# First stage of a decoder kernel: the input loaded in two pieces, its row statistics taken in two parts

## The chip, the core and the metric

The kernel runs on one core of a Trainium2 chip. TensorE (PE) multiplies matrices and transposes, VectorE (DVE) and ScalarE (ACT) work elementwise, GpSimd (POOL) helps, and SyncE (SP) issues the DMA transfers. The metric is the time of one execution on the device in microseconds (us); lower is better.

## The reference

Six layers on an input of 8 batches of 256 tokens by 256 features, all float32, each adding its result to the input. Only the first one matters for the change: a layer norm over the features and causal attention with 16 heads of 64.

```
x = x + L0_attn(layernorm(x), Wq, Wk, Wv, bq, bk, bv, Wo, bo)
  layernorm: (x - mean) / sqrt(var + 1e-05), over the features of one token
  q, k, v = einsum('bse,hed->bhsd', x, W) + b          for each of Wq, Wk, Wv
  scores  = q k^T / 8, masked to the lower triangle; softmax; out = attn v; out @ Wo + bo
```

Behind it stand a cross attention, a quantised feed-forward layer, a second attention, a cluster attention and a mixture of experts.

## The kernel before

Everything lies in on-chip memory once it is loaded. `x` is [128 partitions, 16 tiles, 256 features]: a tile is 128 tokens, a batch is two tiles (`TT` = 2, `NT` = 16, `B` = 8). Each engine runs a program of its own, written by hand in five stages; `next_stage` is a barrier at which all four compute engines meet. Semaphores order the work inside a stage, and every engine executes its instructions strictly in the order in which they are written.

SP issues all first loads at once, in a fixed order: `x` (2 MB) as one transfer, then the query, key and value weights `wq`, `wk`, `wv` (1 MB each), six small ones (biases and two scalars, counted together by the semaphore `loaded["small"]`), the output weights, and what later stages need.

DVE waits for `x`, takes the row statistics of all 16 tiles (`bn_stats`, one instruction for a tile), meets the others at the first barrier, makes three small reductions of a constant, waits for the six small loads, and turns the statistics into means and variances (`aggregate`: 16 `bn_aggr`). ACT takes the square root of the 16 variances (`root`), then loads its function table for the exponential. DVE inverts the roots and normalises batch 0.

The float32 products are made of two parts: each weight `w` and each activation is split into a rounded part (`hi`, by ACT) and a rest (`lo`, by DVE), and one product is three matmuls, hi x hi, hi x lo and lo x hi. `first_parts("qk")` on ACT makes `wq_hi` and `wk_hi`, `second_parts("qk")` on DVE makes `wq_lo` and `wk_lo`; each of them is one instruction over 128x2048.

The attention runs as `body(-1)`, `body(0)`, a loop over batches 1 to 6, `body(7)`, `body(8)`. A body has 16 slots, one for each head, and `a0.plan` puts the jobs into the slots. `body(-1)` only prepares batch 0: in slot 3 the normalised input is made, in slot 6 PE transposes it (job `xT`) and ACT and DVE split it into `xn_hi` and `xn_lo`; in slots 9, 11, 13 and 15 PE makes the query and key tiles t0 to t3 (a tile is two heads; jobs alternate between two PSUM banks, 6 and 7). What reads a job's bank and splits its result is called its *keep*: ACT writes `q_hi` and `k_hi`, then DVE writes `q_lo_heads` and `k_lo_heads`. The keeps of t0, t1 and t2 stand one slot behind their jobs, that of t3 in its own slot. The next job in a bank waits for the keep of the one before. Between `body(-1)` and `body(0)`, `batches` calls a function `early`: ACT makes `wv_hi` and `wo_hi` there, DVE `wv_lo` and `wo_lo`. `body(0)` starts with the row maxima (`rowmax`) of the first scores on DVE; ACT's exponentials follow, and PE cannot go on without them.

PE waits in front of its whole stage for `wq_lo` and `wk_lo` (`pe.wait_ge(w_lo, 2)`), ahead of the transposes too.

Of the kernel before, what the change touches and what calls it, by code (L numbers as in the profile page):

```python
# [33 lines left out]
B, S, D = 8, 256, 256  # L34
# [3 lines left out]
H = 16  # L38
# [216 lines left out]
def build_in(nc, A, out, ctx):  # L255
# [3 lines left out]
    def sem(name):  # L259
        return ctx.enter_context(nc.semaphore(name))  # L260
# [184 lines left out]
    tile_banks = bank[5:8]  # L445

    stage_done = sem("stage_done")
    loaded = {n: sem(f"loaded_{n}") for n in ("x", "ctx", "wq", "wk", "wv", "wo", "narrow0", "narrow1", "ffn", "expert", "small", "c_tok0", "c_tok")}
    stored = [sem(f"stored{u}") for u in range(2)]
    waited = sem("waited")  # L450
    consts, const_fill = sem("consts"), sem("const_fill")
    ln_var, ln_std = sem("ln_var"), sem("ln_std")
    w_hi, w_lo, w_turned, w_kept = sem("w_hi"), sem("w_lo"), sem("w_turned"), sem("w_kept")
    w_dequant = sem("w_dequant")
    peak_local, peak_global, scales = sem("peak_local"), sem("peak_global"), sem("scales")
# [75 lines left out]
    def _(pe):  # L531
# [19 lines left out]
        def attention(s, a, w, causal, cross):  # L551
# [3 lines left out]
            def job(b, name, half=None):  # L555
# [21 lines left out]
                elif name[0] == "v":  # L577
                    if cross:
                        pe.wait_ge(s.src, b + 1)
                    tokens = slice(int(name[1]) * P, (int(name[1]) + 1) * P)  # L580
                    if causal:
                        pe.wait_ge(w_lo, 3)
                        heads = slice(int(name[2]) * 512, (int(name[2]) + 1) * 512)
                        last = product(to[:], of_chunk(a.src_parts, tokens), of_chunk((w.v_hi, w.v_lo), heads))
                    else:
                        last = product(to[:, 0:D], of_chunk(a.src_parts, tokens), of_chunk(a.wv_parts, slice(0, D)))
                else:
                    pe.wait_ge(s.kept[a.at["xT"][0]], a.nth_for(of, "xT")[1])
                    cols, all_tokens = slice(int(name[1]) * P, (int(name[1]) + 1) * P), slice(0, S)
                    if half != 1:  # L590
                        last = product(to[:, 0:S], of_chunk((w.q_hi, w.q_lo), cols), of_chunk(a.xn_parts, all_tokens))
                    if half != 0:
                        if cross:
                            pe.wait_ge(s.src, of + 1)
                        last = product(to[:, S:2 * S], of_chunk((w.k_hi, w.k_lo), cols), of_chunk(a.src_parts, all_tokens))
# [212 lines left out]
                            job(name, of)  # L808

        next_stage(pe, 1)  # L810
        pe.wait_ge(w_lo, 2)
        attention(s0, a0, w0, True, False)
        next_stage(pe, 2)
        pe.wait_ge(loaded["narrow0"], 16 * 4)
# [197 lines left out]
    def _(act):  # L1012
# [17 lines left out]
        def attention(s, a, w, causal, cross, stage):  # L1030
# [55 lines left out]
                    for name in a.kept_at_once(b, slot):  # L1086
                        job(b, name)

            root(stage, ACT.Exp)
            if causal:  # L1090
                first_parts("qk")
                act.wait_ge(loaded["small"], 16 * N_SMALL)
                act.activation(bq[:], bq[:], ACT.Copy, scale=SCALE0)
                act.activation(sim_neg[:, 0:1], sim_ab[:, 0:1], ACT.Copy, scale=-1.0)
                act.activation(sim_neg[:, 1:2], sim_ab[:, 1:2], ACT.Copy, scale=-1.0, bias=math.log(ONE))
                act.activation(sim_half[:], sim_ab[:], ACT.Copy, scale=0.5)
            else:

                for to, frm, by in ((w.q_hi, w.q, SCALE1), (w.k_hi, w.k, 1.0), (a.wv_parts[0], w.v, 1.0)):
                    act.activation(to[:], frm[:], ACT.Copy, scale=by).then_inc(s.w_hi, 1)  # L1100
            batches(act, body, lambda: first_parts("vo") if causal else None)

        def narrow_attention(s, a, w, stage):
            def exponential(g):
# [202 lines left out]
    def _(dve):  # L1307
# [45 lines left out]
            dve.drain()  # L1353
            dve.tensor_tensor(wt, wt, w_peak[:].unsqueeze(2).to_broadcast(list(wt.shape)), ALU.mult)

        dve.wait_ge(loaded["x"], 16)
        with dve.Fori(0, B) as b:
            row_stats(b, written_here=False)

        def second_parts(names):  # L1360

# [10 lines left out]
        def attention(s, a, w, causal, cross, stage):  # L1372
# [36 lines left out]
            def body(b):  # L1409
                prev, now, after = around(b)  # L1410
                for slot in SLOTS:
# [20 lines left out]
                    if slot == 3 and after:  # L1432
# [3 lines left out]
                        normalise(a.xn, b + 1).then_inc(s.xn, 1)  # L1436
                        if not now and causal:
                            second_parts("qk")
                        elif not now:
                            narrow_weights()  # L1440
                    h, n = head(b, slot, OUT)
# [7 lines left out]
                        aggregate(range(NT - TT))  # L1449
                    for name in a.kept_in(b, slot):  # L1450
                        job(b, name)
                    if causal and slot == a.job_slot("o") and not isinstance(b, int):
                        dve.wait_ge(loaded["ffn"], 16 * 3)
                        dequant(b - 1)
# [6 lines left out]
                dve.tensor_tensor(w.k_lo[:], w.k[:], w.k_hi[:], ALU.subtract)  # L1461
                dve.tensor_tensor(a.wv_parts[1][:], w.v[:], a.wv_parts[0][:], ALU.subtract).then_inc(s.w_lo, 1)

            variances(stage, LAST_TILES if stage == 2 else range(NT))
            if not causal:
                dve.memset(a.v[:], 0.0)
            inverse_std(stage)
            if causal:
                batches(dve, body, lambda: second_parts("vo"))
            else:  # L1470
                batches(dve, body)

        def scale_of(n, k, tiles, steps=None):

# [119 lines left out]
        for rows, lo, hi in ((top_rows, 0, HD1), (lo_rows, HD1, PAD), (one_rows, HD1, HD1 + 2)):  # L1594
            dve.tensor_reduce(rows[:], ident[:].rearrange("p (g r) -> p g r", r=PAD)[:, :, lo:hi], mybir.AxisListType.XY, ALU.add,
                              negate=rows is lo_rows)
        dve.wait_ge(loaded["small"], 16 * N_SMALL)
        attention(s0, a0, w0, True, False, 1)
        next_stage(dve, 2)
        narrow_attention(s1, a1, w1, True, 2)  # L1600
# [421 lines left out]
    def _(sp):  # L2022
        def load(to, name, group):
            sp.dma_start(to[:], A[name]).then_inc(loaded[group], 16)

        load(x, "x", "x")
        for n in "qkv":
            load(raw0[n], f"w{n}", f"w{n}")
        for to, name in ((bq, "bq"), (bk, "bk"), (bv, "bv"), (bo0, "bo0"), (bo1, "bo1"), (sim_ab, "sim_ab")):
            load(to, name, "small")  # L2030
        load(raw_o, "wo", "wo")
        for n in ("gate", "up", "down"):
            load(nat[n], n, "ffn")
# [72 lines left out]
```

## Time and profile before

| | |
|---|---|
| median of three runs | 1260.76 us (1259.72 to 1261.25) |
| the profiled execution | 1259.78 us, of which 1257.9 us is the span from the first to the last instruction |
| PE busy | 1057.6 us, 84% of the span |
| DVE busy | 906.9 us, 72% |
| ACT busy | 717.9 us, 57% |
| POOL busy | 203.8 us, 16% |
| mean granted TensorE clock | 0.94 of full speed |

Busy shares are averages over five stages. The change touches the stretch before PE's first product and the first few tiles behind it, so that stretch is what has to be read.

### The profile page before, as it was taken

The page shows a single profiled execution, that of the slowest core. Times are in us where ns is not written, and L with a number is a line of the kernel's source. Part 1 is how long each engine was busy: PE and PEld are TensorE (multiplying, and loading weights), DVE is VectorE, ACT ScalarE, POOL GpSimd, SP SyncE. Part 2 cuts the span into 40 slices and gives each one's busy share as a digit, 9 for nine tenths or more (in the row PEclk, how much of TensorE's full clock was granted, in tenths as well). Part 3 has the DMA queues.
Part 4 walks back from the last instruction along what each step waited for, and adds up shares of the span by engine and source line. Part 5 has one row for each costly group of instructions (what it writes and reads, how often), then busy time and mean ns, then how long its engine had stood idle before and what let it go on. Part 6 is the DMA issues. An engine that isn't in the chain of part 4 may idle for free.

```text
span 1257.9 us, 26301 instructions
## 1 busy us (share of the span) xinstructions
PE 1057.6 (84%) x9380; PEld 843.8 (67%) x9380; DVE 906.9 (72%) x2225; ACT 717.9 (57%) x1557; POOL 203.8 (16%) x353
## 2 busy tenths in 40 slices
PE   0899999999998589999779930958999986689897
PEld 0788878888886467777544410857777754588787
DVE  4687787787776478888554688447888864687866
ACT  2585585576575255656453867314665652457656
POOL 1000000000000144444100220003333312300100
PEclk9999999999999799999979975979999996899999
DMA  8000000000001100000000000010000001000000
GB/s 334 2 2 1 1 0 0 0 0 0 0 1 64 55 2 2 2 2 2 1 1 0 1 0 0 0 67 1 2 3 2 2 1 67 1 9 10 17 9 27
DMA packets 6441, 21.70 MB, mean 17 GB/s; under 512 B 1488, under 2 KB 3792, under 8 KB 5328
## 3 DMA queue, kind: packets, MB, share of 16 engines
q1 hardware_dynamic: 6352, 20.48, 4.3%
q8 instruction: 59, 0.97, 0.3%
q14 instruction: 30, 0.25, 0.1%
HBM read 18.38 MB, written 2.10 MB: 16 GB/s over the span
## 4 chain that ended last, share of the span: by engine, by line
PE 57%; DVE 20%; issue 12%; ACT 6%; DVEq 3%; DMA 1%; SPq 0%; POOL 0%; ACTq 0%; POOLq 0%
PE bank L539 24%; PE duo L728 7%; PE bank L753 5%; PE duo L618 4%; PE duo L860 3%; DVE rowmax L1417 3%; PE bank L664 2%; PE bank L785 2%; PE bank L780 2%; PE bank L548 2%; DVE peaks L1500 1%; DVE p L1430 1%; PE bank L643 1%; DVE gate L1655 1%; DVE acc L1823 1%
## 5 line engine op out<-in xcount | busy, mean ns | idle before, releaser
L1500 DVE TENSOR_REDUCE peaks<-duo 128x4 f32<-128x1024 f32 x128 | 156.5, 1222 | 53.1 <-PE duo L728 49.7
L1083 ACT ACTIVATE p<-duo,rowmax 128x128 f32<-128x128 f32 (+1 forms) x256 | 106.3, 425 | 111.9 <-DVE rowmax L1417 110.9
L1108 ACT ACTIVATE pT<-duo 128x1024 f32<-128x1024 f32 x128 | 131.4, 1026 | 35.7 <-PE duo L734 26.3
L1417 DVE TENSOR_REDUCE rowmax<-duo 128x1 f32<-128x128 f32 (+1 forms) x256 | 78.9, 351 | 42.4 <-PE duo L618 42.2
L728 PE MATMUL duo<-hi,q 32*128 32x256 f32 x512 | 80.1, 329 | 9.7 <-DVE q_shift L1518 6.4
L860 PE MATMUL duo<-downT_w,up 128*128 128x256 f32 x192 | 43.8, 393 | 51.7 <-DVE up L1684 51.7
L734 PE MATMUL duo<-q,hi 32*128 32x256 f32 x512 | 80.1, 330 | 3.1 <-ACT pT L1108 3.1
L860 PEld LDWEIGHTS duo<-downT_w,up 128*128 128x128 f32 x192 | 37.9, 198 | 58.0 <-DVE up L1684 52.5
L1936 POOL TENSOR_SCALAR q_shift<-hi,top_rows 128x256 fp32r<-128x256 f32 x64 | 59.0, 922 | 108.7 <-ACT hi L1115 108.2
L728 PEld LDWEIGHTS duo<-hi,q 32*128 32x128 f32 x512 | 48.5, 184 | 37.7 <-issue 19.6
L1430 DVE TENSOR_SCALAR p<-p,rowinv 128x128 f32<-128x128 f32 (+1 forms) x256 | 70.4, 318 | 4.6
L548 PE MATMUL bank<-ident,wide_xn 128*128 128x128 f32 x160 | 27.3, 302 | 54.0 <-DVE wk_lo L1370 26.9
L1115 ACT ACTIVATE hi<-bank 128x512 fp32r<-128x512 f32 x64 | 38.4, 599 | 58.4 <-PE bank L539 58.4
L753 PE MATMUL bank<-pT,v 128*32 128x256 f32 x1024 | 68.5, 385 | 0.0
L728 PE MATMUL duo<-k_ones,q_shift 32*128 32x256 f32 x512 | 66.6, 276 | 0.0
L734 PE MATMUL duo<-q_shift,k_ones 32*128 32x256 f32 x512 | 66.3, 276 | 0.0
L1603 DVE TENSOR_REDUCE peak<-gate (+2 forms) x60 | 47.2, 789 | 25.6 <-ACT gate L1173 25.6
L1177 ACT ACTIVATE expertT_w<-gate,inv 128x512 int16 (+4 forms) x44 | 43.5, 996 | 36.3 <-DVE up L1684 18.1
L664 PE MATMUL bank<-pT,v 128*64 128x256 f32 (+1 forms) x512 | 55.7, 338 | 8.2 <-DVE mix_lo L1445 7.7
L1271 ACT ACTIVATE hidden<-bank,expert_b 128x256 f32<-128x256 f32 x128 | 51.8, 477 | 17.3 <-PE bank L539 16.9
L1133 ACT ACTIVATE weighed<-bank 128x256 f32<-128x256 f32 x64 | 24.6, 385 | 64.1 <-PE bank L753 64.1
L1901 POOL TENSOR_TENSOR x<-x,bo 128x512 f32 (+1 forms) x8 | 10.3, 1287 | 313.8 <-DVE wide_xn L1320 313.8
(295 smaller groups left out, 3338.1 us busy)
## 6 DMA issues: line engine op xcount, KB each, us to landing
x<-in_x SPq DMA_DIRECT2D x1, 2048.0 KB, 8.1
ctxT<-in_ctxT SPq DMA_DIRECT2D x1, 2048.0 KB, 8.1
expertT_w<-in_expertT SPq DMA_DIRECT2D x1, 2048.0 KB, 8.3
out<-y SPq DMA_DIRECT2D x8, 256.0 KB, 2.1
c_tok<-in_c_tok SPq DMA_DIRECT2D x1, 1792.0 KB, 7.8
wq<-in_wq SPq DMA_DIRECT2D x1, 1024.0 KB, 10.0
wk<-in_wk SPq DMA_DIRECT2D x1, 1024.0 KB, 12.0
wv<-in_wv SPq DMA_DIRECT2D x1, 1024.0 KB, 14.1
```

The costliest lines, as they stand in the source:

```text
L539: last = pe.matmul(to, stationary[i](c), moving[j](c), start=(i, j, c) == (0, 0, 0), stop=(i, j) == PARTS[-1] and c == chunks - 1)
L664: last = pe.matmul(bank[5][g * rows:(g + 1) * rows, q0:S], a.v[:, kt, i, :], a.pT[:, i % a.ring, kt * S:(kt + 1) * S - q0], start=part == ...
L728: scored = pe.matmul(duo[0][:, to], (a.q, a.q_shift)[part][r, t, at], (a.hi[:, :, 1], a.k_ones)[part][r, t, :], start=part == 0, stop=part ...
L734: turned = pe.matmul(duo[1][:, to], (a.hi[:, :, 1], a.k_ones)[part][r, t, at], (a.q, a.q_shift)[part][r, t, :], start=part == 0, stop=part ...
L753: last = pe.matmul(bank[4][i * PAD:(i + 1) * PAD, 0:S], a.v[b % 2][:, kt, 4 * m + i, :], a.pT[:, (2 * n + i // 2) % 4, (i % 2 * TT + kt) * ...
L860: last = pe.matmul(bank[u][:, tt * D:(tt + 1) * D], o_stage[u][:, m, tt * P:(tt + 1) * P], downT_w[:, m, :], start=m == 0, stop=m == FT - 1)
L1083: last = act.activation(a.p[:, h % a.p_ring, col:col + nk], bank[SCORES_IN[h]][:, col:col + nk], ACT.Exp, bias=rowmax[:, h, qt:qt + 1], ac ...
L1108: act.activation(a.pT[:, g % 4, :], duo[1][:], ACT.Exp).then_inc(s.exp, 1)
L1417: last = dve.tensor_reduce(rowmax[:, h, qt:qt + 1], bank[SCORES_IN[h]][:, col:col + nk], AX, ALU.max, negate=True)
L1430: last = dve.tensor_scalar(at, at, rowinv[:, last_h, qt:qt + 1], None, ALU.mult)
L1500: dve.tensor_reduce(a.peaks[:, g // 2 % 2, g % 2 * 2:g % 2 * 2 + 2, :].rearrange("p i q -> p (i q)"), duo[0][:].rearrange("p (q k) -> p q ...
L1936: pool.tensor_scalar(a.q_shift[:, t, :], a.hi[:, t, 0, :], top_rows[:], None, ALU.mult)
```

## The change

Loads: `x` comes in two transfers. The two tiles of batch 0 (256 KB) go first, with a semaphore of their own (`x0`); then `wq`, `wk` and the six small ones; then the other 14 tiles (1792 KB), then `wv` and the rest as before.

Statistics: DVE waits for the first piece only and takes the statistics of two tiles ahead of the barrier. Behind the barrier it aggregates those two, without a wait for the small loads, and ACT takes two square roots; the table for the square root stays loaded. The other 14 tiles are taken two at a time, at the ends of slots 9 to 15 of `body(-1)`, so between the keeps of t0 to t3. DVE waits for the second piece of `x` and for the small loads in slot 3, behind `wq_lo` and `wk_lo`. In `early` DVE aggregates the 14 tiles, makes `wv_lo`, inverts the 14 roots and makes `wo_lo`; ACT makes `wv_hi`, takes the 14 roots, loads the table for the exponential and makes `wo_hi`.

PE: the wait for `wq_lo` and `wk_lo` moves from the front of the stage into the jobs t0 to t3 of `body(-1)`.

```diff
-        pe.wait_ge(w_lo, 2)
         attention(s0, a0, w0, True, False)
...
                     pe.wait_ge(s.kept[a.at["xT"][0]], a.nth_for(of, "xT")[1])
+                    if isinstance(b, int) and b < 0:
+                        pe.wait_ge(w_lo, 2)
...
-            root(stage, ACT.Exp)
             if causal:
+                ready(ACT.Sqrt, 0)
+                act.wait_ge(first_var, 1)
+                act.activation(std[:, 0:TT], moments[:, 0:TT, 1], ACT.Sqrt, bias=eps_col[:]).then_inc(first_std, 1)
                 first_parts("qk")
...
-            batches(act, body, lambda: first_parts("vo") if causal else None)
+            def early():
+                first_parts("v")
+                act.wait_ge(ln_var, 1)
+                act.activation(std[:, TT:NT], moments[:, TT:NT, 1], ACT.Sqrt, bias=eps_col[:]).then_inc(ln_std, 1)
+                ready(ACT.Exp, 1)
+                first_parts("o")
+
+            batches(act, body, early)
...
-        dve.wait_ge(loaded["x"], 16)
-        with dve.Fori(0, B) as b:
-            row_stats(b, written_here=False)
+        def tile_stats(tiles):
+            for t in tiles:
+                dve.bn_stats(stats[:, t, :], x[:, t, :])
+
+        dve.wait_ge(loaded["x0"], 16)
+        tile_stats(range(TT))
...
                             second_parts("qk")
+                            dve.wait_ge(loaded["small"], 16 * N_SMALL)
+                            dve.wait_ge(loaded["x"], 16)
...
+                    if isinstance(b, int) and b < 0 and slot > H - B:
+                        tile_stats(range((slot - H + B) * TT, (slot - H + B + 1) * TT))
...
+            def early():
+                dve.drain()
+                aggregate(range(TT, NT)).then_inc(ln_var, 1)
+                second_parts("v")
+                dve.wait_ge(ln_std, 1)
+                dve.reciprocal(rstd[:, TT:NT], std[:, TT:NT])
+                second_parts("o")
...
-        load(x, "x", "x")
-        for n in "qkv":
+        sp.dma_start(x[:, 0:TT, :], A["x"][:, 0:TT, :]).then_inc(loaded["x0"], 16)
+        for n in "qk":
             load(raw0[n], f"w{n}", f"w{n}")
         for to, name in ((bq, "bq"), (bk, "bk"), (bv, "bv"), (bo0, "bo0"), (bo1, "bo1"), (sim_ab, "sim_ab")):
             load(to, name, "small")
+        sp.dma_start(x[:, TT:NT, :], A["x"][:, TT:NT, :]).then_inc(loaded["x"], 16)
+        load(raw0["v"], "wv", "wv")
```

The first place is DVE from its start to `xn_lo`, before. A row is a line of the kernel, the operation, what it writes and reads, and the shape written.

```order
L1314 BN_STATS stats<-x 128x6
L1357 REGISTER_ALU
L1357 COMPARE_AND_BRANCH
L1595 TENSOR_REDUCE top_rows<-ident 128x1
L1595 TENSOR_REDUCE lo_rows<-ident 128x1
L1595 TENSOR_REDUCE one_rows<-ident 128x1
L1326 BN_AGGR moments<-stats 128x2 x16
L1337 RECIPROCAL rstd<-std 128x16
L1320 TENSOR_SCALAR wide_xn<-x,moments,rstd 128x256 x2
L1367 SCALAR_TENSOR_TENSOR wq_lo<-wq,wq_hi 128x2048
L1370 TENSOR_TENSOR wk_lo<-wk,wk_hi 128x2048
L1379 TENSOR_TENSOR xn_lo<-bank,xn_hi 128x512
```

The same place on DVE in the changed kernel, whose line numbers differ:

```order
L1369 BN_STATS stats<-x 128x6 x2
L1620 TENSOR_REDUCE top_rows<-ident 128x1
L1620 TENSOR_REDUCE lo_rows<-ident 128x1
L1620 TENSOR_REDUCE one_rows<-ident 128x1
L1337 BN_AGGR moments<-stats 128x2 x2
L1485 RECIPROCAL rstd<-std 128x2
L1331 TENSOR_SCALAR wide_xn<-x,moments,rstd 128x256 x2
L1381 SCALAR_TENSOR_TENSOR wq_lo<-wq,wq_hi 128x2048
L1384 TENSOR_TENSOR wk_lo<-wk,wk_hi 128x2048
L1393 TENSOR_TENSOR xn_lo<-bank,xn_hi 128x512
```

The loop over 16 tiles became two statistics, and 16 aggregations became two.

The second place is DVE from the keep of t3 to the first row maxima, before:

```order
L1389 SCALAR_TENSOR_TENSOR q_lo_heads<-bank,bq,q_hi 128x256
L1391 SCALAR_TENSOR_TENSOR k_lo_heads<-bank,bk,k_hi 128x256
L1370 TENSOR_TENSOR wv_lo<-wv,wv_hi 128x2048
L1370 TENSOR_TENSOR wo_lo<-raw_o,wo_hi 128x2048
L1417 TENSOR_REDUCE rowmax<-duo 128x1 x4
```

And in the changed kernel, from the statistics ahead of the keep of t3:

```order
L1369 BN_STATS stats<-x 128x6 x2
L1403 SCALAR_TENSOR_TENSOR q_lo_heads<-bank,bq,q_hi 128x256
L1405 SCALAR_TENSOR_TENSOR k_lo_heads<-bank,bk,k_hi 128x256
L1369 BN_STATS stats<-x 128x6 x2
L1337 BN_AGGR moments<-stats 128x2 x14
L1384 TENSOR_TENSOR wv_lo<-wv,wv_hi 128x2048
L1493 RECIPROCAL rstd<-std 128x14
L1384 TENSOR_TENSOR wo_lo<-raw_o,wo_hi 128x2048
L1431 TENSOR_REDUCE rowmax<-duo 128x1 x4
```

Statistics now stand around the keep, and the aggregation and an inversion stand between it and the row maxima. Ahead of the keeps of t0, t1, t2 and t3 stand two, four, four and two statistics, behind t3's the last two.

The third place is ACT at the same point, before:

```order
L1040 ACTIVATE q_hi<-bank,bq 128x256
L1041 ACTIVATE k_hi<-bank,bk 128x256
L1018 ACTIVATE wv_hi<-wv 128x2048
L1018 ACTIVATE wo_hi<-raw_o 128x2048
L1083 ACTIVATE p,rowsum<-duo,rowmax 128x128
```

And in the changed kernel:

```order
L1042 ACTIVATE q_hi<-bank,bq 128x256
L1043 ACTIVATE k_hi<-bank,bk 128x256
L1020 ACTIVATE wv_hi<-wv 128x2048
L1108 ACTIVATE std<-moments,eps_col 128x14
L1024 ACT_TABLE_LOAD
L1024 ACTIVATE warm<-eps_col 128x1
L1020 ACTIVATE wo_hi<-raw_o 128x2048
L1085 ACTIVATE p,rowsum<-duo,rowmax 128x128
```

The root, the table load and the small activation that asks for it moved from the front of the stage to between `wv_hi` and `wo_hi`.

## Rows read from the trace of the kernel before

**Rows 1.** Two windows: stretch, length; busy us (instructions) by engine; clock, DMA share, GB/s

```profile
0.00:27.00 27.00, 0.08 (x1) 0.11 (x2) 13.03 (x40) 7.26 (x11) 3.39 (x14) 1.00 0.95 375
27.00:46.00 19.00, 13.29 (x91) 11.88 (x91) 9.76 (x15) 8.17 (x14) 0.00 (x0) 1.00 0.06 21
```

**Rows 2.** The chain that ended last, 0 to 70 us: start, length, what

```profile
5.31 12.06 DMA sim_ab<-in_sim_ab
...
17.47 1.18 DVE moments L1326 x16
...
20.50 1.81 ACT wq_hi L1018
...
24.62 2.21 DVE wk_lo L1370
...
26.92 1.10 PE bank L548 x4
...
28.68 0.70 DVE xn_lo L1379
...
29.42 4.70 PE bank L539 x24
...
35.95 1.69 PE bank L539 x12
...
44.82 0.55 DVE rowmax L1417 x2
```

**Rows 3.** Timeline of SyncE's queue: start and length of the issue

```profile
0.72 0.39 SPq L2024 DMA_DIRECT2D x<-in_x  x1
...
1.64 0.42 SPq L2024 DMA_DIRECT2D wk<-in_wk  x1
2.11 0.56 SPq L2024 DMA_DIRECT2D wv<-in_wv  x1
...
15.24 0.43 SPq L2024 DMA_DIRECT2D wo<-in_wo  x1
```

**Rows 4.** DMA issues of the page: size, us from issue to landing

```profile
x<-in_x SPq DMA_DIRECT2D x1, 2048.0 KB, 8.1
...
c_tok<-in_c_tok SPq DMA_DIRECT2D x1, 1792.0 KB, 7.8
...
wk<-in_wk SPq DMA_DIRECT2D x1, 1024.0 KB, 12.0
wv<-in_wv SPq DMA_DIRECT2D x1, 1024.0 KB, 14.1
...
c_tok<-in_c_tok SPq DMA_DIRECT2D x1, 256.0 KB, 2.9
```

**Rows 5.** DMA issues of the first 40 us: the last load

```profile
wo<-in_wo SPq DMA_DIRECT2D x1, 256.0 KB, 13.9
```

**Rows 6.** Timeline of DVE and ACT, 9 to 45 us

```profile
9.14 6.01 DVE L1314 BATCH_NORM_STATS2 stats<-x  x16 [9.14 <-DMA x<-in_x]
...
19.00 1.28 ACT L1022 ACT_TABLE_LOAD   x1
...
33.26 0.48 DVE L1389 SCALAR_TENSOR_TENSOR q_lo_heads<-bank,bq,q_hi 128x256 fp32r<-128x256 f32 x1 [3.89 <-ACT k_hi L1041]
...
38.53 0.48 DVE L1389 SCALAR_TENSOR_TENSOR q_lo_heads<-bank,bq,q_hi 128x256 fp32r<-128x256 f32 x1 [0.87 <-ACT k_hi L1041]
...
38.93 0.48 DVE L1391 SCALAR_TENSOR_TENSOR k_lo_heads<-bank,bk,k_hi 128x256 fp32r<-128x256 f32 x1
...
40.19 1.91 ACT L1018 ACTIVATE wo_hi<-raw_o 128x2048 fp32r<-128x2048 f32 x1
40.33 2.29 DVE L1370 TENSOR_TENSOR wv_lo<-wv,wv_hi 128x2048 fp32r<-128x2048 f32 x1 [0.92 <-ACT wv_hi L1018]
...
42.54 2.28 DVE L1370 TENSOR_TENSOR wo_lo<-raw_o,wo_hi 128x2048 fp32r<-128x2048 f32 x1
```

**Rows 7.** One window behind the first exponentials; the clock stands ahead of the DMA share

```profile
48.00:50.00 2.00, 2.00 (x11) 1.90 (x10) 1.76 (x7) 1.49 (x6) 0.00 (x0) 0.50 0.00 0
```

More of the change, by code:

```diff
@@ L447, in build_in @@
     stage_done = sem("stage_done")
-    loaded = {n: sem(f"loaded_{n}") for n in ("x", "ctx", "wq", "wk", "wv", "wo", "narrow0", "narrow1", "ffn", "expert", "small", "c_tok0", "c_tok")}
+    loaded = {n: sem(f"loaded_{n}") for n in ("x0", "x", "ctx", "wq", "wk", "wv", "wo", "narrow0", "narrow1", "ffn", "expert", "small", "c_tok0", "c_tok")}
     stored = [sem(f"stored{u}") for u in range(2)]
@@ L452, in build_in @@
     ln_var, ln_std = sem("ln_var"), sem("ln_std")
+    first_var, first_std = sem("first_var"), sem("first_std")
     w_hi, w_lo, w_turned, w_kept = sem("w_hi"), sem("w_lo"), sem("w_turned"), sem("w_kept")
@@ L1462, in narrow_weights @@
                 dve.tensor_tensor(a.wv_parts[1][:], w.v[:], a.wv_parts[0][:], ALU.subtract).then_inc(s.w_lo, 1)
[L1464 to L1471, printed above, removed]
+            dve.drain()
+            aggregate(range(TT)).then_inc(first_var, 1)
+            dve.wait_ge(first_std, 1)
+            dve.reciprocal(rstd[:, 0:TT], std[:, 0:TT])
+            dve.drain()
+            def early():
+                dve.drain()
+                aggregate(range(TT, NT)).then_inc(ln_var, 1)
[3 more added lines that the diff above has]
+                second_parts("o")
+            batches(dve, body, early)
         def scale_of(n, k, tiles, steps=None):
@@ L1596, in _ @@
                               negate=rows is lo_rows)
-        dve.wait_ge(loaded["small"], 16 * N_SMALL)
         attention(s0, a0, w0, True, False, 1)
```

## The prediction

> **What bounds the kernel now.** I read the busy windows first. PE has 84% of the whole span, but in the first 27 us it does next to nothing, while the DMA engines are 0.95 busy [rows 1]. So the stage behind the barrier starts late, and what moves its start moves everything behind it: no later stage waits for a clock time, and the last of the early loads lands at 15.24 + 13.9 = 29.1 us [rows 3, 5], long before anything but batch 0 could need it.
>
> The chain of waits then says what those 27 us are [rows 2]. The aggregation of the statistics stands until the last of the small loads has landed, at 5.31 + 12.06 = 17.4; then come the aggregation, root, table load, `wq_hi`, `wq_lo` and `wk_lo`, strictly one after another, and only then PE's transposes (26.92), `xn_lo`, and t0 at 29.42. The second landmark is the first `rowmax` at 44.82, in front of which DVE and PE have done all that `body(-1)` and `early` ask for. From `rowmax` on the two programs are the same, so the change is worth the difference in when `rowmax` starts.
>
> **When the loads land.** The loads land in the order of their issue: `x` at 0.72 + 8.1 = 8.8, `wk` at 1.64 + 12.0 = 13.6 (with `wq` between: 2 MB in 4.8 us, 2.4 for 1 MB), `wv` at 2.11 + 14.1 = 16.2, the small ones at 17.4, 1.2 later [rows 2 to 4]. In the changed order:
>
> The first piece of `x` has no row in the stage's own queue; the same shape and size is the first piece of `c_tok`, 2.9 us into an idle queue [rows 4]. That gives 3.6; the far bound is 8.8, as if it landed with all of `x`. `wk` has 2.25 MB up to its end, 0.25 MB more than `x` had at 8.8: 9.4. The second piece of `x` has behind it the 4 MB that landed at 13.6, plus the small ones' 1.2: 14.8. Below, 13.6, if the small ones cost no time; above, 17.4, if it shares with the `wv` behind it. I take 14.8, as the rows add up to it. That a split transfer costs nothing of size by itself the `c_tok` pair shows: the second piece landed 7.8 after its own issue, with one issue (some 0.4, [rows 3]) ahead of it, so both within about 8.2, against 8.1 for `x` in one.
>
> **The early part.** Two statistics take 2 x 0.376 (6.01 / 16) [rows 6] and the aggregation of two 0.15 (1.18 / 16 each) [rows 2]; root, inversion and normalising together took less than the 1.85 us from the aggregation's end at 18.65 to `wq_hi` at 20.50 [rows 2]. From 3.6 on, normalising ends at about 7 and the transposes (1.1) at 8, hidden behind the loads: `wq` is there at about 7.0 (0.75 MB less than `x` in one) and `wk` at 9.4. `wk_hi` runs from 9.5 to 11.4, `wk_lo` behind it to about 13.7. Then DVE waits for the second piece: until 14.8, released at 15.0. Queued behind that wait are `xn_lo` and with it PE. `xn_lo` ends at 15.7 (0.70), t0 starts at 15.75 instead of 29.42 [rows 2]. That is 13.7 us. Even with the first piece at 8.8, the two `hi` parts from 11 on and the two `lo` parts behind them would end at about 17.4, and 11 us would be left.
>
> **The middle.** Now DVE's 14 statistics (5.3 us) stand between the keeps. Before, t0's keep starts 3.84 after t0's product (33.26 against 29.42), a keep takes 0.88 (38.53 to 38.93 + 0.48), a product of a tile 1.69 and its keep can start 2.58 after it (38.53 against 35.95); t0 and t1 together take 4.70, because t0 runs slowly [rows 2, 6]. Walking through DVE's order from 15.7:
>
> - two statistics fit under t0's product; t0's keep 19.6 to 20.5
> - four (1.5 us) to 22.0; t1 was ready at 15.75 + 4.70 + 0.9 = 21.3; its keep to 22.85
> - four to 24.35; t2 could start at 20.5 and be ready at 23.1; its keep to 25.2
> - two to 26.0; t3 could start at 22.9 and be ready at 25.5; its keep to 26.85
>
> Before, t3's keep ended 10.0 after the start of t0 (39.41 against 29.42), now 11.1. So most of the statistics lie in time in which DVE waited for a keep anyway, and 1.1 us of them show.
>
> **The end of the preparation.** Behind t3's keep, two statistics to 27.6, 14 aggregations (14 x 0.074 = 1.0) to 28.65. ACT has made `wv_hi` meanwhile and stands at the wait for the variances; `wo_hi` and the exponentials are queued behind that wait. The root takes 0.3 to 29.0. The table load is 1.28, and `wq_hi` counts as started 1.5 after the load's start [rows 2, 6]: 30.5. `wo_hi` 1.8 to 32.3. DVE's `wv_lo` (28.65 to 30.9) and the second inversion (0.25) lie beside that; then `wo_lo` waits for `wo_hi` and takes 2.28, to 34.6. Before, `wo_hi` was made while `wv_lo` ran, and from t3's keep to `rowmax` it was 5.4 us; now it is 7.7. That loses 2.4, since the aggregation, the root and the table load have moved from one serial place, ahead of `wq_hi`, to another.
>
> `rowmax` starts at 34.6 instead of 44.82: 13.7 - 1.1 - 2.4 = **10.2 us** earlier. PE's moved wait costs nothing: `xn_lo` comes later than `wk_lo` on the same engine.
>
> On the table load a page speaks against this. The Trainium skill (ScalarE: Activation LUTs, section What ACT_TABLE_LOAD costs) says that each switch of a table also costs a drain of about 1.38 us. The load here runs from 19.00 for 1.28 us and `wq_hi` follows at 20.50 [rows 2, 6], so this trace shows no such drain; by the rule the estimate would be 1.4 us less gain, about 1251.5.
>
> **The sum.** The profiled execution took 1259.78, 1.9 over its span of 1257.9; less 10.2 that is 1249.6. It lies 1.0 below the median of the runs shown (1260.76), from which the same gain gives 1250.6. I say 1250.1, between the two. What a measurement of this kernel can tell from no change is about 0.2%, 2.5 us.
>
> **The rivals.**
>
> *The second piece of x comes late or the first tiles run slowly (1251 to 1254).* If it lands with `wv` at 17.4, everything moves by 2.6: 1252.7. Apart from that, t0 follows 7 us without PE work, where before the transposes ended 1.4 us ahead of it. PE's granted clock was 0.50, 1.2 of 2.4 GHz, at 48 to 50, behind PE's idle time ahead of the first exponentials [rows 7]; the clock column reads 1.00 around t0, but t0 took some 3.0 of the 4.70 that two tiles took, and a tile later 1.69 [rows 2]. If all four tiles take some 2.6 to 3.0, t3 is ready about 1.4 later: 1251.5. A longer table switch, as in the page's rule above, is another 1.4: its load with a pause behind it would hold `wo_hi`, `wo_lo` and `rowmax`. For these speaks that the order of landings is tight; against them, that each has a row that says otherwise. Chance 0.22 for the loads and the clock, 0.03 for the table.
>
> *The statistics hide entirely (1246 to 1248).* If the second piece lands at 13.6, `wk_lo` sets the pace, and t0 starts 1.1 earlier: 1249. If the unrolled statistics are also shorter than in the loop (0.376 is with register work between them), another 1 us falls away. Chance 0.10.
>
> *Nothing changes (1258 to 1263).* If the first barrier or the first piece waited for what it waited for before, the gain would be gone; but only DVE held the barrier (statistics until 15.15), and it would have to lose 10 us again. Chance 0.03.
>
> *Slower: the second piece lands last (1264).* DVE stands in slot 3 at one wait, and PE, ACT's keeps and all of batch 0 are behind it. Were the loads not served in order, the big second piece could end with the last of all, at 29.1 [rows 3, 5]; then t0 starts at 29.95 and `rowmax` comes 18.85 later, at 48.8: 4.0 slower, 1263.8. It decides once the piece lands after 25, where t0 at 25.95 gives back the 10.2. For it: the second piece is issued ninth, behind small transfers. Against it: `wv`, issued before the small ones, landed before the last of them, and `x`, `wk`, `wv` in their order [rows 2 to 4]. Chance 0.03.
>
> The Trainium skill (DMA: Bandwidth & Descriptors, section Two DMAs through the same engine are not ordered) says that nothing orders transfers across the 16 engines, which is this rival's rule; the landings in this trace came in order of issue, without a guarantee that they do.
>
> **How the numbers follow.** My forecast, 1248.5 to 1251, has 0.59; with the late or slow case at 0.25 and the hidden one at 0.10 that leaves 0.06 for no change and slower. The range for eight in ten takes in the hidden case down to 1247 and the late one up to 1254. Faster by over 0.2% holds all but the last two cases: 0.94; within 0.2% 0.03; slower 0.03.
>
> **What would show it.** After the change: the first statistics at about 4 us; `wq_hi` at 7; DVE released by the second piece of `x` at about 15, `xn_lo` there; t0 at 15.7; t3's keep ending 11 us later, with statistics between the keeps and hardly an idle gap on DVE from 19.6 on; the table load at about 29 and `wo_hi` behind it; `wo_lo` waiting for `wo_hi`; `rowmax` at 34.6; from there equal distances to the end. Wrong would be: a landing of the second piece beyond 16, PE tiles of 2.6 us behind t0, or a distance from t0 to `rowmax` other than 18.9.

## The result: 1250.1 us, and where the trace parts from the working

| | before | after |
|---|---|---|
| median | 1261.01 us (1259.72 to 1266.61, 4 runs) | 1250.1 us (1249.27 to 1251.1, 4 runs) |
| the profiled execution, its span | 1259.78, 1257.9 us | 1250.29, 1248.5 us |
| first `rowmax` | 44.82 us | 34.16 us |
| third pair's `rowmax` | 53.56 us | 44.04 us |
| load of `ctxT` issued, a mark at the end of the first stage's scores | 402.50 us | 392.93 us |

The ratio after to before is 0.9905, with a 95% interval from 0.9879 to 0.9931. The number of the forecast stands; one of its steps fell, two of its terms were mis-sized, and one reading of the landings was too wide. The step that fell is what most of the experiments are about.

This is the chain that ended last in the kernel after (start us, length us, what), which answers to [rows 2]:

```profile
5.32 9.46 DMA x<-in_x
...
14.87 0.70 DVE xn_lo L1393
...
15.61 5.50 PE bank L540 x24
...
22.01 0.48 DVE q_lo_heads L1403
...
26.02 0.39 DVE k_lo_heads L1405
26.41 0.66 DVE stats L1369 x2
...
27.15 1.05 DVE moments L1337 x14
...
28.22 0.31 ACT std L1108
28.54 1.28 ACT L1024
...
30.04 1.81 ACT wo_hi L1020
...
31.87 2.29 DVE wo_lo L1384
34.16 0.54 DVE rowmax L1431 x2
...
44.04 0.61 DVE rowmax L1431 x2
```

The stretch from the small loads over the aggregation, the root, the table, `wq_hi` and the two `lo` parts is gone from the front. t0 starts at 15.61 instead of 29.42 [rows 2], 13.8 us earlier. The aggregation, root and table load come back behind t3's keep (26.41), and 10.66 us are left at the first `rowmax`.

The loads, by the answer on DMA issues (KB, us from issue to landing): the second piece, two of the weights, the first piece and the first of the small loads:

```profile
x<-in_x SPq DMA_DIRECT2D x1, 1792.0 KB, 9.5
...
wk<-in_wk SPq DMA_DIRECT2D x1, 1024.0 KB, 7.9
wv<-in_wv SPq DMA_DIRECT2D x1, 1024.0 KB, 11.4
...
x<-in_x SPq DMA_DIRECT2D x1, 256.0 KB, 3.2
...
bq<-in_bq SPq DMA_DIRECT2D x1, 4.0 KB, 6.8
```

The first piece landed at 3.9 (0.72 + 3.2), `wk` at 9.5, the second piece at 14.8 (5.32 + 9.46), `wv` (issued at 5.82) at 17.2: the big loads came in the order of their issue, as in [rows 4]. The small `bq`, issued at 2.11 behind `wk`, landed at 8.9, ahead of it.

The timeline of the kernel after (start, busy time, engine, line, operation, tiles; in brackets idle time and what ended it) shows two things that were not forecast. `wk_lo` took 2.96 us instead of 2.21 to 2.28 [rows 2, 6], and GpSimd's addition of the output bias to `x` ran beside it. And PE stood still for 6.85 us ahead of the first score that needs an exponential:

```profile
10.84 1.49 POOL L1925 TENSOR_TENSOR x<-x,bo 128x512 f32<-128x512 f32 x1 [7.75 <-DMA sim_ab<-in_sim_ab]
11.51 2.96 DVE L1384 TENSOR_TENSOR wk_lo<-wk,wk_hi 128x2048 fp32r<-128x2048 f32 x1 [0.31 <-ACT wk_hi L1020]
...
35.70 0.40 PE L615 MATMUL duo<-causal,ident 128*128 128x256 bf16 x1 [6.85 <-ACT p L1085]
```

Behind that pause the granted clock is low. These are windows of the kernel after (columns as in [rows 1]; the clock stands ahead of the DMA share):

```profile
30.00:32.00 2.00, 0.00 (x0) 0.00 (x0) 0.64 (x3) 1.84 (x2) 0.00 (x0) 0.87 0.00 0
...
38.00:40.00 2.00, 2.00 (x11) 2.00 (x11) 1.97 (x9) 0.91 (x4) 0.00 (x0) 0.50 0.00 0
...
42.00:44.00 2.00, 2.00 (x23) 1.62 (x22) 0.39 (x1) 1.43 (x5) 1.11 (x1) 1.00 0.00 0
```

Where the clock reads 0.50 (1.2 GHz), the matmul pairs of a tile start 0.43 us apart (38.20, 38.62, 39.05); at 1.00 (2.4 GHz) 0.23 to 0.24 (23.29, 23.52, 23.75). The counts of the windows, 11 and 23, are of different mixes of matmuls. Before, the low clock ended by 50.1, 3.7 us after PE's restart at 46.36; after, it ended at 41.7, 6.0 us after the restart at 35.70 (windows of half a microsecond). From the first `rowmax` to the third pair's it takes 9.88 us instead of 8.74. From PE's restart to the third pair both chains run on PE alone. These are two tiles and the transposes between them, before and then after:

```profile
48.18 2.48 PE bank L539 x12
50.66 0.33 PE duo L643 x3
50.98 1.41 PE bank L539 x12
```

```profile
37.67 2.86 PE bank L540 x12
40.53 0.64 PE duo L646 x3
41.17 1.70 PE bank L540 x12
```

They take 5.20 instead of 4.22 us, 0.98 of the 1.14 that the distance grew. So 1.1 of the 10.66 us are given back there; 9.52 are left at the third pair, 9.57 at `ctxT`.

### The profile page after: what moved, and what is told of

The parts are those of the page before. It is cut to its first block, busy times and chain, and to the rows that moved or that the text cites. A ratio compares the mean times of both kernels' runs of the same rounds, so it can differ in the third digit from the quotient of the medians.

```text
span 1248.5 us, 26262 instructions
## 1 busy us (share of the span) xinstructions
PE 1059.8 (85%) x9380; PEld 846.7 (68%) x9380; DVE 906.0 (73%) x2226; ACT 717.6 (57%) x1558; POOL 203.3 (16%) x353
## 4 chain that ended last, share of the span: by engine, by line
PE 57%; DVE 20%; issue 12%; ACT 6%; DVEq 3%; DMA 1%; SPq 0%; POOL 0%; ACTq 0%; POOLq 0%
PE bank L540 25%; PE duo L731 7%; PE bank L756 5%; PE duo L621 4%; PE duo L862 4%; DVE rowmax L1431 3%; PE bank L667 2%; PE bank L788 2%; PE bank L783 2%; PE bank L549 2%; DVE p L1444 1%; PE bank L646 1%; DVE gate L1679 1%; DVE peaks L1525 1%; DVE acc L1847 1%
## 5 line engine op out<-in xcount | busy, mean ns | idle before, releaser
L862 PEld LDWEIGHTS duo<-downT_w,up 128*128 128x128 f32 x192 | 37.8, 198 | 58.1 <-DVE up L1708 52.7
L1847 DVE SCALAR_TENSOR_TENSOR acc<-hidden,gates,acc 128x512 f32<-128x512 f32 x56 | 42.0, 750 | 23.1 <-ACT hidden L1282 20.3
```

What stands on the lines that cost most here:

```text
L862: last = pe.matmul(bank[u][:, tt * D:(tt + 1) * D], o_stage[u][:, m, tt * P:(tt + 1) * P], downT_w[:, m, :], start=m == 0, stop=m == FT - 1)
```

## The experiments

The column us has medians; the four landmarks are us from the start of the profiled execution. "Stage 1" is the issue of `ctxT`. From the third pair's `rowmax` to it, before, after and e1 to e7 take 348.9 to 349.1 us, so nothing happens in between that an edit moved.

| kernel | us | ratio to before (95%) | t0 | first `rowmax` | third pair | stage 1 |
|---|---|---|---|---|---|---|
| before | 1261.01 | | 29.42 | 44.82 | 53.56 | 402.50 |
| after | 1250.1 | 0.9905 (0.9879 to 0.9931) | 15.61 | 34.16 | 44.04 | 392.93 |
| e1 loads only | 1264.1 | 1.0026 (1.0009 to 1.0044) | 33.37 | 48.94 | 57.72 | 406.79 |
| e2 statistics only | 1253.09 | 0.9929 (0.991 to 0.9948) | 19.41 | 37.95 | 48.01 | 397.00 |
| e3 statistics together | 1252.07 | 0.9922 (0.9902 to 0.9941) | 15.08 | 37.44 | 46.89 | 395.87 |
| e4 busy pause | 1248.87 | 0.9895 (0.9877 to 0.9914) | 15.22 | 33.78 | 43.11 | 392.07 |
| e5 root behind `wo` | 1247.56 | 0.9899 (0.9883 to 0.9916) | 15.73 | 32.35 | 41.96 | 390.99 |
| e6 later waits | 1248.81 | 0.9912 (0.9895 to 0.9928) | 14.29 | 32.36 | 41.37 | 390.47 |
| e7 busy start | 1246.53 | 0.9898 (0.9878 to 0.9918) | 15.54 | 32.37 | 41.90 | 390.95 |
| e8 `wo` in `body(0)` | 1246.68 | 0.9883 (0.9867 to 0.99) | 15.12 | 29.55 | 38.77 | 389.11 |
| e9 three together | 1244.36 | 0.9868 (0.9852 to 0.9885) | 14.64 | 27.82 | 36.51 | 386.87 |
| e10 `wo` one slot earlier | 1243.89 | 0.987 (0.9853 to 0.9886) | 14.28 | 27.45 | 36.71 | 386.44 |

The times alone can't tell neighbours apart. In stages 2 to 4, which no kernel here edits, single executions differ: from the issue of `ctxT` to that of `expertT` it took 429.4 us before (402.50 to 831.88), 430.7 after, 434.4 in e4. So a step is judged by its rows, the whole by the ratio. Each ratio is to runs of the kernel before in the same session; e1 to e4, e5 to e8, and e9 with e10 ran on three different chips.

**e1, the loads without the statistics.** The order of the loads alone, in the kernel before; DVE waits for both pieces.

```diff
+        dve.wait_ge(loaded["x0"], 16)
         dve.wait_ge(loaded["x"], 16)
...
-        load(x, "x", "x")
+        sp.dma_start(x[:, 0:TT, :], A["x"][:, 0:TT, :]).then_inc(loaded["x0"], 16)
...
+        sp.dma_start(x[:, TT:NT, :], A["x"][:, TT:NT, :]).then_inc(loaded["x"], 16)
```

> The kernel before with only its loads in the changed order: two pieces of x around the query and key weights and the small ones; DVE waits for both pieces and takes all 16 statistics ahead of the barrier as before. My theory, by which the gain comes from starting on one batch's statistics and not from the order of the loads by itself: the second piece lands at 14.8, the statistics run from 15.1 to 21.1, the aggregation starts at about 21.8 instead of 17.47, and everything behind it is 4.3 us later than in the kernel before: first row maxima at 49.1, time about 1265. Rival, that the order of the loads brings the gain: at or below the kernel before, 1251 to 1260.

The chain of e1:

```profile
21.42 1.18 DVE moments L1326 x16
...
33.37 4.87 PE bank L539 x24
...
48.94 0.55 DVE rowmax L1418 x2
```

The aggregation starts 3.95 us later than before (17.47, [rows 2]) since all 16 statistics now wait for a piece that lands behind the query and key weights, at 14.4 (5.38 + 8.97), and `rowmax` 4.1 later. The loads' new order by itself makes the kernel slower, by 0.1 to 0.4%.

**e2, the statistics without the loads.** Against the kernel after: `x` in one transfer, all loads in the old order, two statistics first and 14 among the keeps.

```diff
-        dve.wait_ge(loaded["x0"], 16)
+        dve.wait_ge(loaded["x"], 16)
...
+        load(x, "x", "x")
+        for n in "qkv":
...
-        sp.dma_start(x[:, TT:NT, :], A["x"][:, TT:NT, :]).then_inc(loaded["x"], 16)
```

> The changed kernel with the loads of the kernel before: x in one transfer ahead of query, key and value weights and the small ones; the statistics stay in two parts. My theory: x lands at 8.8, batch 0 is normalised at about 12.4, but the small loads land at 17.4 and xn_hi, which stands behind them on ACT, ends at 18.5; t0 starts at about 19.3 instead of 15.6 (changed kernel) or 29.4 (before), the row maxima 18.55 behind it at 37.9, time about 1253.8. So some 10 of the 13.8 us of earlier start come from the split statistics and the moved waits, under 4 from the loads. Rival, that loads and statistics only work together: time at 1259 to 1261, t0 at 28 or later.

The chain of e2:

```profile
5.39 12.17 DMA sim_ab<-in_sim_ab
...
19.41 5.50 PE bank L540 x24
```

10.0 of the 13.8 us at t0 come from the split statistics, which no longer stand with the root and the table between the small loads and the weights, together with the moved waits; no run separates them. By the rows of before, the wait for the small loads is worth 1.8 us at most (from the end of DVE's reductions at 15.69 to the aggregation at 17.47), and PE's wait 1.8 (from the end of `wk_lo` at 26.83 to that of `xn_hi` at 28.65); by this estimate more than half of the 10.0 is the split. What gates t0 here is the landing of the small loads (5.39 + 12.17 = 17.56): ACT waits for them, makes four small activations from them and only then `xn_hi`, at 18.07. The new order of loads brings the other 3.8, but only with the statistics split.

**e3, the 14 statistics in one block** behind t3's keep instead of between the keeps.

```diff
-                    if isinstance(b, int) and b < 0 and slot > H - B:
-                        tile_stats(range((slot - H + B) * TT, (slot - H + B + 1) * TT))
...
             def early():
+                tile_stats(range(TT, NT))
```

> The changed kernel with the 14 later statistics in one block behind the keep of t3 instead of between the keeps. My theory, by which most of them are hidden between the keeps: t3's keep ends at 26.2 instead of 26.4, and the block of 14 x 0.33 = 4.7 us stands on the path; the aggregation ends at 32.0 instead of 28.2, the row maxima start at 38.0 instead of 34.2, time about 1254. Rival, that the wait for ACT or PE sets the end of the preparation and where the statistics stand makes no difference: 1250.

The chain of e3:

```profile
15.08 5.39 PE bank L540 x24
...
27.08 3.27 DVE stats L1369 x10
...
30.42 1.05 DVE moments L1337 x14
```

From t0 to `rowmax` it took 22.4 us against 18.55 after: 3.8 us of the 14 statistics' 4.6 or so (3.27 for ten) come onto the path as soon as no keep's wait covers them. Their place between the keeps is worth that much.

**e4 and e7, a busy PE.** Both add matmuls of constants into a PSUM bank that nothing reads then, and leave the rest as in the kernel after: e4 50 of them in PE's pause ahead of the exponentials, e7 42 ahead of t0.

```diff
+            def fill(times):
+                for _ in range(times):
+                    pe.matmul(bank[5][:].rearrange("p (g n) -> p g n", g=2)[:, :, 0:P], ident16[:],
+                              causal16[:].unsqueeze(1).to_broadcast([P, 2, P]), start=True, stop=True)
...
+                    if isinstance(b, int) and b == 0 and slot == 2:
+                        fill(50)
```

In e7 the last two lines are `if isinstance(b, int) and b < 0 and slot == 8:` and `fill(42)`.

> The changed kernel with 50 matmuls added (128x256, bfloat16, into a bank that nothing uses yet) on PE between the tile t5 and the scores of the second pair, where PE otherwise stands idle from 28.8 to 35.7 us; their results are not used. My theory: the 1.1 us between the earlier row maxima (10.7) and the gain left at the third pair of heads (9.5) go to the low clock after that pause, which holds until 40.9. With PE busy until about 34.4 the granted clock stays at 1.00, the scores and tiles t6 and t7 run at 1.4 us a tile instead of 2.9, and the distance from the first to the third pair's row maxima is 7.1 to 8 us instead of 9.9; time 1247.5 to 1248.5. Rival, that the distance is set by DVE and ACT: it stays at 9.5 or more, time 1250. Second rival, that the added matmuls delay the scores: 1250 to 1252.

> The changed kernel with 42 matmuls added on PE (128x256, bfloat16, results not used) between the transposes of batch 0 and the tile t0, where PE otherwise stands idle from 8.2 to 15.6 us. My theory: t0 and t1 ran at the low clock (5.5 us together) because of that idle time; with PE at work they take 3.4 to 3.6, t1's keep on DVE waits for the four statistics ahead of it and no longer for the tile, t3's keep ends at about 25.0 instead of 26.4 and the row maxima start at about 32.8. Rival, that the statistics on DVE set the pace anyway: row maxima within 0.3 of 34.16. Second rival, that the added matmuls themselves delay t0: t0 later than 15.8.

Windows of e4:

```profile
34.00:36.00 2.00, 0.68 (x9) 0.56 (x11) 1.51 (x6) 1.65 (x7) 0.00 (x0) 1.00 0.00 0
36.00:38.00 2.00, 1.52 (x16) 1.32 (x15) 1.96 (x8) 2.00 (x9) 0.00 (x0) 0.96 0.00 0
38.00:40.00 2.00, 2.00 (x11) 2.00 (x11) 1.96 (x9) 1.13 (x5) 0.00 (x0) 0.50 0.00 0
```

The clock no longer fell in the pause, but it fell at 37.8, while PE was working, and came back at 41.2. `rowmax` to third pair took 9.33 instead of 9.88: 0.55 less, where 1.9 to 2.8 less were expected. (In the kernel after the clock came back at 41.7, not at the 40.9 of the expectation.) In the scores at 35.3 to 36.5 the full clock brought little, as PE then waited 0.47 us for DVE's `k_lo_heads`, ahead of the tile at 36.96; and the low clock met the two tiles behind it. So the rival, that DVE sets the distance, holds in that first part, and what a full clock throughout would give was not seen.

The timeline of PE in e7:

```profile
7.83 6.71 PE L675 MATMUL bank<-causal,ident 128*128 128x256 bf16 x42
...
15.54 0.51 PE L540 MATMUL bank<-xn_hi,wq_hi 128*128 128x256 f32 x2 [1.00 <-DVE xn_lo L1400]
```

and its chain:

```profile
15.54 1.69 PE bank L540 x12
...
24.22 0.39 DVE k_lo_heads L1412
```

With PE at work ahead of t0, t0 takes 1.69 us and t3's keep ends 9.07 behind t0's start instead of 10.80. So the first tiles are slow because PE stood idle ahead of them, and that cost 1.7 us; against e5, e6 and e8, in which t1 ran faster and t3's keep ended 10.3 behind t0's start, it is 1.25. By the times of its matmuls it is the low clock: a pair took 0.63 us in 16 to 20 us of the kernel after, as it did at 38 to 40 where the clock reads 0.50, and 0.39 later (at 22.02). The granted clock does not show it; it reads 1.00 in 16 to 20.

**e5 and e8, less between the aggregation and `rowmax`.** e5 makes `wo_hi` ahead of the wait for the variances and `wo_lo` ahead of the inversion; e8 moves both into `body(0)`, `wo_hi` to the end of slot 5 and `wo_lo` to that of slot 7. The edit of e5, then of e8:

```diff
-                first_parts("v")
+                first_parts("vo")
...
-                first_parts("o")
...
-                second_parts("v")
+                second_parts("vo")
...
-                second_parts("o")
```

```diff
+                    if causal and isinstance(b, int) and b == 0 and slot == 5:
+                        first_parts("o")
...
-                first_parts("o")
...
+                    if causal and isinstance(b, int) and b == 0 and slot == 7:
+                        second_parts("o")
...
-                second_parts("o")
```

> The changed kernel with the 14 roots and the table load behind wo_hi on ACT, and the second inversion behind wo_lo on DVE. My theory, by which the end of the preparation is the serial row aggregation, root, table load, wo_hi, wo_lo: wo_hi is made beside the statistics and ends at 29.1, wo_lo follows wv_lo at once and ends at 32.6, the inversion takes 0.25, the row maxima start at 32.85 instead of 34.16, 1.3 us earlier. Time about 1249. Rival, that DVE's own work sets it: row maxima within 0.3 of 34.16.

> The changed kernel with wo_hi and wo_lo moved out of the preparation into the body of batch 0 (ACT slot 5, DVE slot 7); they are needed first in the body of batch 1. My theory: the row maxima start at 30.6, 3.5 us earlier (wo_hi, 1.8, hides the inversion; wo_lo 2.29), PE's pause shrinks with it, and in the body of batch 0 the two pieces fall partly into idle time of ACT and DVE, so that 2 to 3 us of gain are left at the end of the stage. Time 1247 to 1248.5. Rival, that a body has no idle time to spare and the pieces cost there what they saved: 1250.

The chain of e5, then of e8:

```profile
26.78 1.04 DVE moments L1336 x14
27.82 2.17 DVE wv_lo L1383
29.99 2.20 DVE wo_lo L1383
32.20 0.15 DVE rstd L1492
32.35 0.48 DVE rowmax L1430 x2
```

```profile
27.22 2.17 DVE wv_lo L1385
29.40 0.15 DVE rstd L1496
29.55 0.48 DVE rowmax L1432 x2
...
50.33 2.20 DVE wo_lo L1385
```

In e5 the root and the table load lie beside DVE's two `lo` parts, and the end of the aggregation is 4.53 us ahead of `rowmax`, not 5.96: 1.4 us, about the 1.3 expected. (t1 ran faster in that execution, which makes the other 0.4.) In e8 the stretch holds only `wv_lo` and the inversion: 2.33 us instead of 5.96, 3.6 less. (t0 starts 0.5 earlier and t1 ran faster, which makes the other 1.0 of the 4.6 us at `rowmax`.) Stage 1 ends 3.8 earlier: the two parts cost 1.4 of it in `body(0)`, since third pair to `ctxT` is 350.3 instead of 348.9.

**e6, GpSimd beside `wk_lo`.** GpSimd's addition waits until both `lo` parts are made, and DVE's wait for the second piece of `x` moves behind `xn_lo`, to the first of the 14 statistics. All loads are in flight as before.

```diff
-                            dve.wait_ge(loaded["x"], 16)
...
+                    if isinstance(b, int) and b < 0 and slot == H - B + 1:
+                        dve.wait_ge(loaded["x"], 16)
...
+        pool.wait_ge(w_lo, 2)
```

> The changed kernel with DVE's wait for the second piece of x moved from ahead of xn_lo to ahead of the first of the later statistics, and GpSimd's addition of the bias to batch 0 held until wk_lo is made. My theory: wk_lo took 2.96 instead of 2.28 us in the changed kernel because GpSimd's addition ran beside it; without that it takes 2.28 and ends at 13.8, xn_lo no longer waits for x, t0 starts at 14.6 instead of 15.6, the row maxima at about 33.2. Rival, that the loads in flight slow DVE: wk_lo stays at 2.96, t0 starts at 15.2.

The timeline of e6:

```profile
11.34 2.29 DVE L1384 TENSOR_TENSOR wk_lo<-wk,wk_hi 128x2048 fp32r<-128x2048 f32 x1 [0.30 <-ACT wk_hi L1020]
13.87 1.28 POOL L1926 TENSOR_TENSOR x<-x,bo 128x512 f32<-128x512 f32 x1 [10.79 <-DVE wk_lo L1384]
14.29 0.80 PE L540 MATMUL bank<-xn_hi,wq_hi 128*128 128x256 f32 x2 [5.81 <-DVE xn_lo L1393]
```

`wk_lo` is back at 2.29 and GpSimd's addition at 1.28 instead of 1.49, with the same loads running. So the two engines slowed each other, and the loads did not slow DVE. t0 starts 1.3 us earlier than after, and `rowmax` 1.8; t1 ran faster, as in e5 and e8, which makes the other 0.5.

**e9 and e10, the better version.** e9 is e6, e8 and a fill of 36 ahead of t0 together; e10 is e9 with `wo_hi` in slot 4 and `wo_lo` in slot 5, ahead of that slot's keeps.

```diff
-                    if causal and isinstance(b, int) and b == 0 and slot == 5:
+                    if causal and isinstance(b, int) and b == 0 and slot == 4:
                         first_parts("o")
...
+                    if causal and isinstance(b, int) and b == 0 and slot == 5:
+                        second_parts("o")
...
-                    if causal and isinstance(b, int) and b == 0 and slot == 7:
-                        second_parts("o")
```

> The changed kernel with three of the edits together: the later waits for x and of GpSimd, 36 unused matmuls between the transposes and t0, and wo_hi and wo_lo in the body of batch 0 (ACT slot 5, DVE slot 7). My theory, by which the three pieces stand on one serial path and add up: t0 at 14.3 and at the full clock, t3's keep ends at 23.4, the row maxima start at 27.5 instead of 34.16; the first stage behind the third pair's row maxima takes 1.4 us longer than in the changed kernel, as in the run with wo in the body; time about 1244.5. Rival, that another engine sets the path once DVE is relieved: row maxima at 29 or later, 1247.

> As the run with the three together, but wo_hi in ACT's slot 4 and wo_lo in DVE's slot 5, ahead of the copy of v11, for which DVE waited 1.24 us in the kernel before. My theory: the 1.4 us that the two pieces cost in the body of batch 0 shrink to about 0.5, time about 1243.5. Rival, that DVE has no such idle time left in this kernel: no difference to the run with the three together, or slower.

The chain of e9:

```profile
14.64 1.70 PE bank L540 x12
...
25.49 2.17 DVE wv_lo L1392
...
27.82 0.48 DVE rowmax L1439 x2
```

t0 comes 1.0 earlier than after, t3's keep ends 9.1 behind it instead of 10.8, and behind that keep (23.72) it takes 4.1 instead of 7.75 us: `rowmax` 6.3 earlier. 6.1 us of that are left at `ctxT`. All four times of e9 (1242.7 to 1245.1) lie below all of after, but the kernel before took 1260.22 in that session instead of 1261.01, and the intervals of the two ratios still touch. In e10 the part from the third pair to `ctxT` is 349.7 instead of 350.4, so the two parts still cost some 0.8 there and not 0.5; its time and that of e9 can't be told apart.

**What sets the low clock's cost.** The distance from the first to the third pair's `rowmax` can be put beside the restart of PE and the end of the low clock (windows of half a microsecond). These are all kernels in whose trace the clock was low from the restart, or (e9, before, e1) from 0.3 to 0.5 us behind it, for 3.4 us:

| kernel | PE's pause | restart | clock back at | restart to clock back | distance |
|---|---|---|---|---|---|
| e9 | 3.12 | 29.29 | 33.0 | 3.7 | 8.69 |
| before | 4.49 | 46.36 | 50.1 | 3.7 | 8.74 |
| e1 | 4.49 | 50.48 | 54.4 | 3.9 | 8.78 |
| e6 | 6.83 | 33.90 | 38.0 | 4.1 | 9.01 |
| e3 | 10.74 | 38.97 | 44.1 | 5.1 | 9.45 |
| e7 | 6.84 | 33.90 | 39.1 | 5.2 | 9.53 |
| e5 | 5.31 | 33.82 | 39.4 | 5.5 | 9.61 |
| after | 6.85 | 35.70 | 41.7 | 6.0 | 9.88 |
| e2 | 6.83 | 39.49 | 45.9 | 6.4 | 10.06 |

In these rows each further microsecond until the clock is back goes with half a microsecond of distance: (10.06 - 8.69) / (6.4 - 3.7) = 0.5, and the rows between lie within 0.12 of that line. The pause's length does not order the table: 6.83, 6.84 and 6.85 us gave 4.1, 5.2 and 6.0 after the restart, and 10.74 us only 5.1. In e4, e8 and e10 the clock was full at the restart and fell 1.5 to 2.5 us later, for 3.4 us too; they took 9.33, 9.22 and 9.26, half a microsecond more than the 8.69 to 8.78 of e9, before and e1. So the time at the low clock alone does not give its cost; it matters which work it meets, and the line above holds only for a low clock that stands from the restart on. What decides when the clock falls and comes back is open.

## Why the prediction came out as it did, step by step

**Loads.** The big loads landed at 3.9, 9.5 and 14.8, where they were forecast (3.6, 9.4, 14.8), in order of issue. The rivals of a late second piece are gone with that. That all loads land in the order of their issue was read too widely: in the kernel before `bq` landed at 15.8 (2.72 + 13.1), ahead of `wv` at 16.2, which was issued 0.6 earlier, and after it landed ahead of `wk`. The rule of the Trainium skill (DMA: Bandwidth & Descriptors, section Two DMAs through the same engine are not ordered), that nothing orders transfers across the 16 engines, agrees with these two; no two big loads changed places in the traces of before and after.

**`wk_lo`.** Mis-sized: 2.96 instead of 2.28, to 14.47 instead of 13.7. The cover was the wait for the second piece (14.8), so the path lost nothing by it. e6 shows both, the contention and that it is the next limit. The Trainium skill (SBUF — State Buffer, section Who interferes with whom) says that a VectorE instruction with two inputs in SBUF contends with a GpSimd instruction that reads SBUF, that the shared pair of ports is an exclusive lock, and that the order of issue decides who is blocked. The trace agrees, nearly to the size: GpSimd was still busy for 0.82 us after the start of `wk_lo` (11.51 to 12.33), and `wk_lo` took 0.67 longer than in e6. In e3, e4, e5, e7 and e8, where the two met as well, the overlap was 0.78 to 0.94 us and `wk_lo` took 0.63 to 0.80 longer, each time 0.14 or 0.15 less than the overlap. GpSimd for its part had started 0.36 us ahead of the end of `wq_lo` (8.91 + 2.29 = 11.20) and took 0.21 longer, while `wq_lo` lost nothing. Each time the one that started later lost.

**The middle.** 11.1 us from t0 to the end of t3's keep were forecast, 10.8 measured, against 10.0 before. t0 and t1 took 5.50 instead of 4.70, as t1 too began at low clock; that is the sign of the clock's rival on one tile more. It cost nothing against the working, which had t1's keep wait until 22.0 for four statistics; it started at 22.01. From there the statistics took 0.33 each (1.31 for four in the chain) instead of the loop's 0.376, and a keep 0.78 instead of 0.88, which makes the difference. The price of their cover was in the working only as 1.1 us that show; e3 gives the whole, 3.8 us without the keeps.

**Behind t3's keep.** 7.75 us, as forecast (7.7): statistics, aggregation, root, table load, `wo_hi`, `wo_lo`, strictly in series. The table load took 1.28, the small activation behind it started at once (29.84), `wo_hi` at 30.04. No pause of 1.38 stands there, against the rule of the Trainium skill (ScalarE: Activation LUTs, section What ACT_TABLE_LOAD costs) that was weighed above. The loss of 2.3 us in this place (7.75 instead of 5.41) was real and avoidable: e5 takes 1.4 us back, e8 3.6 at `rowmax`, of which `body(0)` keeps 1.4. From t0 to `rowmax` it was 18.55 instead of 18.9.

**From `rowmax` on: the step that failed.** "From there equal distances to the end" was wrong. The programs are the same, but the clock is not: the low clock ended 6.0 us after PE's restart instead of 3.7, and the distance to the third pair was 1.1 longer. I had put the clock's rival at t0 and the tiles behind it and had read [rows 7] as a sign of it, while the row itself stood behind `rowmax`, in the very stretch that I took as equal. Where the 1.1 went the two chains show: PE's tiles and transposes took longer while the clock read 0.50, and the table shows the same over nine kernels; no kernel kept the clock full through the stretch. That the change brings the longer low clock is not shown: single executions with the same pause gave e6's 4.1 and e2's 6.4.

**The sum.** 10.66 us at `rowmax` where 10.2 were forecast, less 1.14, leaves 9.5 in the rows and 9.49 in the profiled executions. That these agree is partly chance: at the issue of `expertT` only 8.2 were left (831.88 to 823.66), and the stages behind it gave 1.2 back. The forecast from the profiled execution alone was 1249.6, and 1250.29 came. The two errors of opposite sign, +0.5 and -1.1, hide behind a median that lay between two readings. That it came out at 1250.1 to the tenth is luck: the medians lie 10.9 apart, and the interval of the ratio (8.7 to 15.3 us of 1261) would not have told 9.5, 10.2 and 10.9 from one another.

## What to carry to other kernels

Split a load so that what the first work needs comes first, and split the work on it with it: either alone gives less, and the load's order alone lost. Work moved off the front is free only where an engine already waits; count what it meets there (here 0.8 us between the keeps, 2.3 in series behind them) and move the serial rest under something as well. The stretch behind a pause of TensorE is not a constant: read the granted clock there before taking "the same program" for "the same time".

## What was not expected of the hardware

VectorE's 128x2048 subtraction with two inputs in SBUF took 2.96 us beside a GpSimd addition and 2.29 without, the addition 1.49 and 1.28; in six kernels the later of the two lost nearly the whole overlap. A 4 KB load landed ahead of a 1 MB load that was issued before it from the same queue (8.9 and 9.5 us). The granted clock read 1.00 in 16 to 20 us while matmul pairs took 0.63 us, as they do at 0.50, instead of 0.40: there the times of the matmuls tell more than the column. And the clock fell to 0.50 at 37.8 in e4 with PE at work, 1.52 of the 2 us before busy.
